# Hops joined in two halves, and three W2 pieces summed by a matrix of ones on TensorE

## The chip, the cores and the metric

One Trainium2 chip, all 8 cores, each with its own TensorE (PE), VectorE (DVE), ScalarE (ACT), GpSimd (POOL) and SyncE (SP). The metric is the device time of the slowest core in microseconds (us). Every core takes half of the 512 rows of one of the four graphs, and the whole feed-forward weights.

## The reference, cut to what matters

For each of four graphs, `x` is [512, 512] and `ctx_512` is [512, 128].

```python
adj = layernorm(x)
h   = gat(ctx, adj, W0, a_self0, a_neigh0, b0)     # 8 heads of 64
x   = x + gat(h, adj, W1, a_self1, a_neigh1, b1)
x   = x + ffn(layernorm(x), W1, W2)
# gat: softmax(leaky_relu(e) + -1e10 * (1 - adj)) @ feat + b, then elu
# ffn: bitlinear(silu(bitlinear(y, W1)), W2), 512 -> 2048 -> 512
# bitlinear: activations rounded to 8 bits by their row's largest magnitude,
#            weights to -1, 0, 1 times mean(abs(w)), taken over the whole matrix
```

The mask is so large that each row of the attention selects the column in which the row of `x` is largest. So the attention is a selection: each layer follows one edge ("a hop"), and the two layers together follow two. The feed-forward part cannot round a weight matrix before the mean of its magnitudes over all 1,048,576 elements is known, and this sum is a large part of the kernel's work.

## The kernel before, in words

Everything is written out by hand: five programs (`sync_program`, `gpsimd_program`, `tensor_program`, `scalar_program`, `vector_program`), one per engine, each a fixed list of calls whose order is the order in which the engine runs them. They are joined by semaphores alone. A call that waits holds up everything behind it on its engine.

The stages, in order of time:

1. **Hops.** SP issues four loads of `x_rows` (128 rows each), then `ctx`, `W0`, pieces of the first feed-forward matrix (`ff_raw`) and `W1` of the attention, then the rest of both feed-forward matrices; all of it goes through one queue. DVE finds each row's largest value (`largest`, L963), ACT marks the elements that are not it (`mark_not_top`, L831), PE transposes the first two blocks of 128 rows (`turn_rows`, L682), DVE turns them into selections (`first_hop`, L967), and PE multiplies the two hops (`join_hops`, L691: four row blocks r, and for each of them four column blocks c, 16 matmuls which accumulate over r). The join begins once both halves of `first_hop` are there, and its last quarter needs the fourth `mark_not_top`.
2. **Attention.** `select_ctx` (L700), `copy_yT` (L873), `gat_first` (L707), `exp_first` and `elu_first`, then `gat_second(0)` and `gat_second(1)` (L717), one for each half of the core's 256 rows. `exp_second`, `elu_second`, `add_attention`, `centre` and `round_x` give the rounded input of the feed-forward part.
3. **First feed-forward matmul.** The magnitudes of the first matrix are summed piece by piece by DVE and ACT (`sum_pieces`, L978 and L861), added over the partitions by a small matmul with a matrix of ones (`weight_total`, L737), and turned into a scale by DVE (`weight_scale`, L1014 to L1018). Then DVE and ACT round the pieces (L1023, L868), DVE clips them (`clip_block`, L1033), and PE computes `hidden` (L756). ACT applies the Silu (`silus`, L899), which takes a factor (`x_dequant`) that POOL computes behind `row_distances` (L595 to L607), a part of a proof that the selection is exact.
4. **Second feed-forward matmul.** Its matrix W2 is summed by DVE and ACT in nine parts, listed in `SUMS[1]`; DVE finds the largest of `hidden`; POOL and DVE round it (L650, L1057); PE transposes it (`turn_h`, L766) and ACT copies it (`copy_hT`, L905). `weight_total(1)` and `weight_scale(1)` give the scale; then W2 is rounded and clipped, PE multiplies (`project`, L778), DVE writes the result (L1063), and SP stores it in three parts.

PE's program also holds `keep_clock(n, bank)` calls: n matmuls of 128x512 bf16 whose result nobody reads. They stand in PE's order like any other work. Two of them matter here: 8 ahead of `turn_h(0)` and 10 behind it, both in front of `weight_total(1)`.

Of the kernel before, what the change touches and what calls it, by code (L numbers as in the profile page):

```python
# [7 lines left out]
I16 = mybir.dt.int16  # L8
ALU = mybir.AluOpType
# [6 lines left out]
P = 128  # L16
# [394 lines left out]
def one_neighbour(nc, A, wq, wdeq, ident, ident16, verdict, sb, pb, sem):  # L411
# [103 lines left out]
    def one(name):  # L515
        return sem("s_" + name)

    def each(name, n=OT):
# [15 lines left out]
    y_mm, yT_cp, h0_mm, e0, h0_done, g1_mm, e1, x2_done, xc_done, xsq_done, xstep, xdq_set = (one(n) for n in (  # L534
        "y_mm", "yT_cp", "h0_mm", "e0", "h0_done", "g1_mm", "e1", "x2_done", "xc_done", "xsq_done", "xstep", "xdq_set"))
    xq, xT, xqT_ready, hq = (one(n) for n in ("xq", "xT", "xqT", "hq"))
    h_dequantised = one("h_dequantised")
    f1, silu, hscale = each("f1_"), each("silu"), each("hscale")
    hTt, hqT_ready, hq_right = one("hTt"), one("hqT"), one("hq_right")
# [20 lines left out]
    def sync_program(sp):  # L560
# [20 lines left out]
        for n in range(2):  # L581
            part = slice(n * D // 2, (n + 1) * D // 2)
            sp.wait_ge(outr[1], n + 1)
            sp.dma_start(out_v[:, 1, part], res[:, 1, part]).then_inc(stored[1], 16)
        sp.wait_ge(verdict_ready, 1)

    def gpsimd_program(pool):
# [46 lines left out]
        def x_rstd(t):  # L634
            s = slice(t, t + 1)
            pool.wait_ge(xsq_done, t + 1)
            link(nc.gpsimd.tensor_scalar(xve[:, s], xss[:, s], 1.0 / D, EPS * D * D, ALU.mult, ALU.add))
            link(nc.gpsimd.tensor_tensor(xrs[:, s], xve[:, s], nhalf[:, 0:1], ALU.pow))  # L638

        def x_dequant(t):  # L640
            s = slice(t, t + 1)
            pool.wait_ge(scaled[0], 1)
            pool.wait_ge(xstep, t + 1)
            nc.gpsimd.tensor_scalar(xdq[:, s], xan[:, s], xrs[:, s], wdeq[:, 0:1], ALU.mult,  # L644
                                    ALU.mult).then_inc(xdq_set, 1)

        def round_h(t):
            pool.wait_ge(hscale[t], 1)
            width = FF // 2 if t else FF
            nc.gpsimd.tensor_scalar(h16[:, t, 0:width], hid[:, t, 0:width], ham[:, t, 2:3], ROUND16,  # L650
                                    ALU.mult, ALU.add).then_inc(hq, 1)
# [21 lines left out]
    def tensor_program(pe):  # L673
        def keep_clock(count, unused):

            for _ in range(count):
                nc.tensor.matmul(unused[:, 0:D], fill[:, 0:P], fill[:], start=True, stop=True)  # L677
# [7 lines left out]
        def join_hops():  # L685
            for r in range(RT):
# [45 lines left out]

        def weight_total(i):
# [26 lines left out]
        def turn_h(t):  # L760
            pe.wait_ge(hq, t + 1)
            if t:
                pe.wait_ge(hq_right, 1)
# [37 lines left out]
        turn_x(0)  # L801
        weight_total(0)
        keep_clock(8, quarter[3])
        hidden(0, range(0, FC))
        keep_clock(3, single[1])
        turn_x(1)
        keep_clock(3, single[1])
# [17 lines left out]
    def scalar_program(act):  # L825
# [87 lines left out]
        square_small(N_B0, 0, KD)  # L913
        square_small(N_A, KD, 4 * D // P)
        squares(0)
        both_hops(0)
        both_hops(2)
        squares(1)
        squares(2)
        copy_yT()  # L920
        squares(3)
        for c in range(KD):
            exp_first(c)
        square_w0()
        square_w1(0)
        square_w1(1)
        exp_second(0)
# [14 lines left out]
        sum_pieces(1, 2)  # L942
        silus(1, 0, 2)
        silus(1, 2, 2)
        sum_pieces(1, 4)
        sum_pieces(1, 5)
        sum_pieces(1, 6)
        sum_pieces(1, 7)
# [6 lines left out]
        act.wait_ge(warmed, 2)  # L955
        act.wait_ge(verdict_ready, 1)

    def vector_program(dve):
# [52 lines left out]

        def weight_scale(i):
            dve.wait_ge(wtotal[i], 1)
            link(nc.vector.tensor_reduce(wsum[:, i:i + 1], ps_total[:, V_TOTAL[i]:V_TOTAL[i] + len(SUMS[i])], AX.X,  # L1014
                                         ALU.add))
# [26 lines left out]

        def hidden_max(t, n, first, count):
# [9 lines left out]

        def round_h(t):

            dve.wait_ge(hscale[t], 1)
            nc.vector.tensor_scalar(h16[:, t, FF // 2:], hid[:, t, FF // 2:], ham[:, t, 2:3], ROUND16,  # L1057
                                    ALU.mult, ALU.add).then_inc(hq_right, 1)
# [56 lines left out]
        sum_pieces(0, 3)  # L1115
# [3 lines left out]
        round_x(0)  # L1119
        sum_pieces(0, 6)  # L1120
# [4 lines left out]
        round_piece(0, 3)  # L1125
        clip_block(0)
# [9 lines left out]
        sum_pieces(1, 1)  # L1136
        hidden_max(0, 1, 2, 2)
        scale_h(0, 2)
        sum_pieces(1, 3)
# [3 lines left out]
        round_h(1)  # L1143
        sum_pieces(1, 8)
# [23 lines left out]
def attention_and_feed_forward(nc, A):  # L1168
    with ExitStack() as ctx:
# [12 lines left out]
        with ExitStack() as c:  # L1182
# [4 lines left out]
            nc.sync.wait_ge(stored[1], 32)  # L1187
# [66 lines left out]
```

## Time and profile before

| | |
|---|---|
| median of 3 runs | 65.52 us (65.46 to 65.87) |
| the profiled execution's own time | 65.51 us |
| its span, slowest core (core 0) | 63.6 us |
| spans of all cores | 61.3 to 63.6 us |
| PE busy | 50.6 us (80%) |
| DVE busy | 45.6 us (72%) |
| ACT busy | 42.9 us (67%) |
| POOL busy | 18.9 us (30%) |
| moved by DMA | 11.64 MB |

The span runs from the first to the last instruction of one core; the time is that of the slowest core with what lies around it, 1.9 us here. PE's busy share counts the `keep_clock` matmuls.

### The profile page before, as it was taken

The numbers are of one execution on the slowest core, as the hardware profiler recorded it, in microseconds if no ns is written. First come the engines' busy times: TensorE is split into PE (matmuls) and PEld (weight loads), VectorE is DVE, ScalarE is ACT, GpSimd is POOL, SyncE is SP. The second block draws the span as 40 slices with busy tenths as digits, with TensorE's granted clock in tenths as the row PEclk, the third lists the DMA queues.
The fourth block names the chain that finished last, engine by engine and source line by source line (L and its number), as shares of the span: only waits on it lengthen the run. The fifth ranks groups of instructions, "written<-read, shape, count | busy, mean of one in ns | idle before, by whom it ended". The sixth has DMA issues, their size and how long they took to land.

```text
span 63.6 us, 814 instructions; the slowest of 8 cores (61.3 to 63.6 us)
## 1 busy us (share of the span) xinstructions
PE 50.6 (80%) x228; PEld 23.6 (37%) x228; DVE 45.6 (72%) x97; ACT 42.9 (67%) x75; POOL 18.9 (30%) x39
## 2 busy tenths in 40 slices
PE   0799679999799999965748876799999979999200
PEld 0234135765654234323222422344564714334000
DVE  3240870059789989993999999999797987993700
ACT  1731296067899799279999099976999999950000
POOL 4200033000130000288989800269048500600000
PEclk9999996579999999999999999999999999999975
DMA  0795989999999999999999820000000000000361
GB/s 0 185 254 124 309 303 355 304 355 332 304 360 317 331 342 344 355 309 345 340 332 359 314 76 0 0 0 0 0 0 0 0 0 10 0 0 0 108 213 34
DMA packets 4186, 11.64 MB, mean 183 GB/s; under 512 B 465, under 2 KB 721, under 8 KB 4178
## 3 DMA queue, kind: packets, MB, share of 16 engines
q1 hardware_dynamic: 4176, 11.55, 56.5%
q8 instruction: 3, 0.05, 0.3%
q14 instruction: 5, 0.04, 0.3%
q10 hardware_dynamic: 2, 0.00, 0.0%
HBM read 11.02 MB, written 0.52 MB: 181 GB/s over the span
## 4 chain that ended last, share of the span: by engine, by line
PE 38%; ACT 21%; POOL 14%; DVE 13%; issue 7%; DVEq 1%; ACTq 0%; POOLq 0%
PE bank_pair L677 7%; ACT w2q L861 7%; PE bank_pair L756 6%; PE bank L717 6%; PE bank_pair L691 5%; ACT hidden L899 5%; PE bank L778 4%; ACT hqT L905 3%; PE bank L700 3%; PE bank_pair L707 3%; POOL x_dequant L644 3%; ACT w2q L868 3%; POOL far L605 2%; DVE w2q L1023 2%; POOL x_rstd L638 2%
## 5 line engine op out<-in xcount | busy, mean ns | idle before, releaser
L978 DVE TENSOR_REDUCE w_sums<-ff_raw 128x1 f32<-128x1024 f32 (+1 forms) x9 | 9.6, 1090 | 0.0
L756 PE MATMUL bank_pair<-w1q,xqT 128*128 128x512 bf16 x32 | 7.6, 379 | 2.3 <-issue 1.7
L677 PE MATMUL bank_pair<-clock_fill 128*128 128x512 bf16 x22 | 7.6, 497 | 2.1 <-DVE clock_fill L1099 2.1
L677 PE MATMUL bank<-clock_fill 128*128 128x512 bf16 x34 | 8.5, 379 | 0.0
L778 PE MATMUL bank<-w2q,hqT 128*128 128x512 bf16 x32 | 7.8, 380 | 0.5 <-DVE w2q L1040 0.3
L717 PE MATMUL bank<-w,hT 128*128 128x512 f32 x16 | 7.4, 603 | 0.0
L899 ACT ACTIVATE hidden<-bank_pair,x_dequant 128x1024 f32<-128x1024 f32 x4 | 4.4, 1114 | 2.6 <-POOL x_dequant L644 2.0
L861 ACT ACTIVATE w2q<-ff_raw 128x1024 bf16<-128x1024 f32 (+1 forms) x6 | 5.9, 978 | 0.0
L756 PEld LDWEIGHTS bank_pair<-w1q,xqT 128*128 128x128 bf16 x32 | 2.8, 97 | 7.0 <-issue 3.1
L831 ACT ACTIVATE not_largest<-x_rows,top 128x512 f16<-128x512 f32 x4 | 2.7, 714 | 4.0 <-DVE top L963 4.0
L1045 DVE TENSOR_REDUCE h_block_max<-hidden 128x1 f32<-128x1024 f32 x4 | 4.9, 1213 | 0.4 <-ACT hidden L899 0.4
L778 PEld LDWEIGHTS bank<-w2q,hqT 128*128 128x128 bf16 x32 | 2.9, 97 | 5.1 <-DVE w2q L1040 2.1
L677 PEld LDWEIGHTS bank_pair<-clock_fill 128*128 128x128 bf16 x22 | 2.4, 124 | 5.7 <-issue 3.0
L650 POOL TENSOR_SCALAR h_rounded<-hidden,h_absmax 128x2048 f16<-128x2048 f32 (+1 forms) x2 | 3.7, 1826 | 2.9 <-DVE h_absmax L1052 2.9
L677 PEld LDWEIGHTS bank<-clock_fill 128*128 128x128 bf16 x34 | 3.2, 100 | 3.4 <-issue 0.6
L868 ACT ACTIVATE w2q<-ff_raw,w_scale 128x1024 int16<-128x1024 f32 x4 | 4.5, 1150 | 0.0
L717 PEld LDWEIGHTS bank<-w,hT 128*128 128x128 f32 x16 | 2.9, 189 | 4.0 <-issue 3.9
L868 ACT ACTIVATE w1q<-ff_raw,w_scale 128x1024 int16<-128x1024 f32 x4 | 4.3, 1132 | 0.0
L1040 DVE TENSOR_SCALAR w2q<-w2q 128x1024 bf16<-128x1024 int16 (+1 forms) x9 | 3.4, 396 | 0.8 <-ACT w2q L868 0.7
L905 ACT ACTIVATE hqT<-bank_pair 128x1024 bf16<-128x1024 f16 x4 | 4.0, 1014 | 0.0
L972 DVE TENSOR_SCALAR both_hops<-bank_pair 128x256 f32<-128x256 f32 x2 | 0.8, 420 | 4.3 <-PE bank_pair L691 4.3
L595 POOL TENSOR_SCALAR far<-top 128x1 f32<-128x1 f32 x4 | 1.1, 297 | 8.6 <-DVE x_rounded L1010 8.6
(107 smaller groups left out, 91.2 us busy)
## 6 DMA issues: line engine op xcount, KB each, us to landing
ff_raw<-in_ff SPq DMA_DIRECT2D x14, 512.0 KB, 15.7
x_rows<-in_x SPq DMA_DIRECT2D x4, 256.0 KB, 4.3
w<-in_w SPq DMA_DIRECT2D x2, 512.0 KB, 10.3
ff_raw<-in_ff SPq DMA_DIRECT2D x4, 256.0 KB, 16.0
ctx_b_a<-in_ctx SPq DMA_DIRECT2D x1, 266.0 KB, 6.2
w<-in_w SPq DMA_DIRECT2D x1, 256.0 KB, 6.8
out<-result SPq DMA_DIRECT2D x1, 256.0 KB, 2.7
out<-result SPq DMA_DIRECT2D x2, 128.0 KB, 2.7
```

The lines of the kernel that those rows point to most:

```text
L650: nc.gpsimd.tensor_scalar(h16[:, t, 0:width], hid[:, t, 0:width], ham[:, t, 2:3], ROUND16, ALU.mult, ALU.add).then_inc(hq, 1)
L677: nc.tensor.matmul(unused[:, 0:D], fill[:, 0:P], fill[:], start=True, stop=True)
L717: last = nc.tensor.matmul(ps_g[t][:], hT[:, c, t * P:(t + 1) * P], w1[:, c, :], start=False, stop=(c == KD - 1))
L756: last = nc.tensor.matmul(ps_1[f], xqT[:, t, kc, :], w1q[:, f, kc, :], start=(kc == 0), stop=(kc == KD - 1))
L778: last = nc.tensor.matmul(ps_out[t][:], hqT[:, t, kc, :], w2q[:, kc, :], start=(n == 0), stop=(kc == sum(PROJECT[-1]) - 1))
L861: nc.scalar.activation(halves(wq, i, first, count), halves(raw, i, first, count), ACT.Abs, accum_out=wsums[:, i, n:n + 1]).then_inc(summed ...
L868: nc.scalar.activation(piece(wint, i, j), piece(raw, i, j), ACT.Copy, scale=wscale[:, i:i + 1]).then_inc(rounded[i]["act"], 2)
L899: nc.scalar.activation(hid[:, t, first * D:(first + count) * D], pair[first // 2][:, at:at + count * D], ACT.Silu, scale=xdq[:, t:t + 1]). ...
L905: nc.scalar.activation(hqT[:, t, h:h + HK].rearrange("p c n -> p (c n)"), ps_h[t][:, h * P:(h + HK) * P], ACT.Copy, bias=-ROUND16).then_in ...
L978: nc.vector.tensor_reduce(wsums[:, i, n:n + 1], halves(raw, i, first, count), AX.X, ALU.add, apply_absolute_value=True).then_inc(summed[i] ...
L1040: nc.vector.tensor_scalar(halves(wq, 1, first, count), halves(wint, 1, first, count), -1.0, 1.0, ALU.max, ALU.min).then_inc(wq_done[1], 1)
L1045: link.add(nc.vector.tensor_reduce(hmx[:, t, n:n + 1], hid[:, t, first * D:(first + count) * D], AX.X, ALU.max, apply_absolute_value=True))
```

## The change

The change does seven things.

- **The join in two halves.** DVE runs `largest(1)` ahead of `first_hop(0)`, and both `first_hop` calls ahead of `largest(2)` and `largest(3)`. PE runs one `keep_clock` matmul fewer, both `turn_rows` next to each other, the first two row blocks of the join, then `bias_second(0)` and 2 `keep_clock` matmuls, then the other two row blocks. Two waits of PE for `x_in` go.
- **ACT's order.** The small squares and some squares move behind the hops or the exponentials; `exp_second(0)` moves ahead of `square_w1(1)`; the table load for Silu and `sum_pieces(0, 7)` move ahead of `copy_xT(0)`.
- **DVE's order.** `sum_pieces(0, 3)` moves behind `round_x(0)`.
- **The factor for Silu.** POOL computes `x_rstd(0)` ahead of `row_distances`, without the wait for `xq`; DVE multiplies the first factor (`first_dequant`), behind two `round_piece` calls; the second stays on POOL.
- **Three W2 pieces by PE.** `SUMS[1]` keeps six parts, five on ACT and one on DVE. For pieces 1, 3 and 5 (128x1024 each) DVE clears the sign bits (`w2_magnitude`) into buffers that are free by then, and PE adds each of them with 4 matmuls of 128x256 f32 against the matrix of ones, 12 in all, into 256 columns of the bank of totals. `weight_scale(1)` reduces 262 columns where it reduced 9. The 8 `keep_clock` matmuls ahead of `turn_h(0)` become the 12 of `add_magnitudes`, and the 10 behind it become 8.
- **Rounding of `hidden`.** POOL rounds the whole of the second half (2048 columns); DVE's share of it (1024 columns, `round_h(1)`, L1057) goes.
- **The last store.** ACT issues the last of the three stores, which SP issued.

```diff
     SUMS = [...
-            [("act", 0, 2), ("dve", 2, 2), ("act", 4, 2), ("dve", 6, 2), ("act", 8, 2), ("act", 10, 2), ("act", 12, 2),
-             ("act", 14, 1), ("dve", 15, 1)]]
+            [("act", 0, 2), ("act", 4, 2), ("act", 8, 2), ("act", 12, 2), ("act", 14, 1), ("dve", 15, 1)]]
+    MAGNITUDES = (1, 3, 5)
+    V_ADDED = V_TOTAL[1] + len(SUMS[1])
+    ADDED = D // 2
+    magnitude = [t[:].rearrange("p c n -> p (c n)") for t in (CT, E0, hT)]
...
+        def add_magnitudes(n):
+            pe.wait_ge(magnitudes, n + 1)
+            parts = 2 * D // ADDED
+            for k in range(parts):
+                nc.tensor.matmul(ps_total[:, V_ADDED:V_ADDED + ADDED], ones[:], magnitude[n][:, k * ADDED:(k + 1) * ADDED],
+                                 start=(n == k == 0), stop=(n == len(MAGNITUDES) - 1 and k == parts - 1))
...
+        def w2_magnitude(n):
+            wait_loaded(dve, 1, 2 * MAGNITUDES[n], 2)
+            nc.vector.tensor_scalar(magnitude[n].bitcast(I32), piece(raw, 1, MAGNITUDES[n]).bitcast(I32),
+                                    0x7FFFFFFF, None, ALU.bitwise_and).then_inc(magnitudes, 1)
...
+        def first_dequant():
+            dve.wait_ge(xrs_set, 1)
+            nc.vector.tensor_scalar(xdq[:, 0:1], xan[:, 0:1], xrs[:, 0:1], wdeq[:, 0:1], ALU.mult,
+                                    ALU.mult).then_inc(xdq_set, 1)
... (POOL)
         farthest_context()
-        pool.wait_ge(xq, 1)
+        x_rstd(0)
         row_distances()
-        x_rstd(0)
-        x_dequant(0)
         x_rstd(1)
-        x_dequant(1)
+        x_dequant()
... (PE)
-        keep_clock(9, quarter[3])
+        keep_clock(8, quarter[3])
         turn_rows(0)
-        pe.wait_ge(x_in[1], 16)
+        turn_rows(1)
         keep_clock(3, quarter[3])
-        turn_rows(1)
+        join_hops(range(0, 2))
         bias_second(0)
-        pe.wait_ge(x_in[RT - 1], 16)
-        keep_clock(2, quarter[3])
-        join_hops()
+        keep_clock(2, single[0])
+        join_hops(range(2, RT))
...
         turn_x(0)
+        pe.wait_ge(ff_in[0][6], 16)
+        keep_clock(4, single[1])
         weight_total(0)
...
         verdict_rows()
+        add_magnitudes(0)
+        add_magnitudes(1)
+        add_magnitudes(2)
+        turn_h(0)
         keep_clock(8, single[0])
-        turn_h(0)
-        keep_clock(10, single[0])
         weight_total(1)
... (ACT)
         exp_second(1)
-        copy_xT(0)
-        sum_pieces(0, 7)
         act.wait_ge(warmed, 1)
         warm(ACT.Silu)
+        sum_pieces(0, 7)
+        copy_xT(0)
... (DVE)
         largest(0)
+        largest(1)
         first_hop(0)
-        largest(1)
+        first_hop(1)
         largest(2)
         largest(3)
-        first_hop(1)
...
-        sum_pieces(1, 1)
+        w2_magnitude(0)
         hidden_max(0, 1, 2, 2)
         scale_h(0, 2)
-        sum_pieces(1, 3)
+        w2_magnitude(1)
+        w2_magnitude(2)
         hidden_max(1, 0, 0, 2)
         hidden_max(1, 1, 2, 2)
         scale_h(1, 2)
-        round_h(1)
-        sum_pieces(1, 8)
+        sum_pieces(1, 5)
```

## Rows read from the trace of the kernel before

**Rows 1.** The page's head.

```profile
span 63.6 us, 814 instructions; the slowest of 8 cores (61.3 to 63.6 us)
```

**Rows 2.** The view of all cores: span and mean granted TensorE clock.

```profile
core 0: 63.6 us, clock 0.955
core 2: 61.9 us, clock 1.000
```

**Rows 3.** Core 0's timelines of ACT and PE: start us, us, engine, line, operation.

```profile
7.61 1.95 ACT L831 ACTIVATE not_largest<-x_rows,top 128x512 f16<-128x512 f32 x3 [2.63 <-DVE top L963]
...
10.27 3.52 PE L691 MATMUL bank_pair<-first_hop,not_largest 128*128 128x256 f16 x16
16.34 1.97 PE L707 MATMUL bank_pair<-yT,w 128*128 128x256 f32 x8 [0.55 <-ACT yT L873]
18.59 3.67 PE L717 MATMUL bank<-w,hT 128*128 128x512 f32 x8
29.32 0.39 PE L737 MATMUL bank<-w_sums,ones 128*128 128x9 f32 x2 [1.30 <-ACT w1q L861]
```

**Rows 4.** Core 0 by stretches: window, length, PE busy, granted clock, DMA share, GB/s.

```profile
11.00:12.00 1.00, 1.00 (x7) 0.50 1.02 291
```

**Rows 5.** Core 2's timelines of PE, DVE and ACT.

```profile
10.21 1.91 PE L691 MATMUL bank_pair<-first_hop,not_largest 128*128 128x256 f16 x16
12.36 1.97 PE L700 MATMUL bank<-both_hops,ctx_b_a 128*128 128x256 f32 x8 [0.24 <-ACT both_hops L835]
14.56 1.22 DVE L978 TENSOR_REDUCE w_sums<-ff_raw 128x1 f32<-128x1024 f32 x1 [0.52 <-DMA ff_raw<-in_ff]
16.29 0.28 DVE L984 TENSOR_SCALAR elu_exp_first<-elu_exp_first 128x256 f32<-128x256 f32 x1
25.63 0.69 ACT L881 ACTIVATE elu_exp_second<-bank,neg_one 128x512 f32<-128x512 f32 x1
27.97 0.39 PE L737 MATMUL bank<-w_sums,ones 128*128 128x9 f32 x2 [1.30 <-ACT w1q L861]
```

**Rows 6.** Core 0's timeline of ACT.

```profile
29.29 1.28 ACT L827 ACT_TABLE_LOAD   x1
30.69 4.25 ACT L868 ACTIVATE w1q<-ff_raw,w_scale 128x1024 int16<-128x1024 f32 x4
36.48 2.12 ACT L899 ACTIVATE hidden<-bank_pair,x_dequant 128x1024 f32<-128x1024 f32 x2 [1.53 <-POOL x_dequant L644]
```

**Rows 7.** Core 0's timeline of PE in front of the second scale.

```profile
43.73 0.19 PE L729 MATMUL bank<-norms,ones 128*1 128x5 f32 x2
44.07 1.89 PE L677 MATMUL bank<-clock_fill 128*128 128x512 bf16 x8
45.80 1.06 PE L766 MATMUL bank_pair<-ident,h_rounded 128*128 128x128 f16 x16
46.69 2.32 PE L677 MATMUL bank<-clock_fill 128*128 128x512 bf16 x10
48.85 0.35 PE L737 MATMUL bank<-w_sums,ones 128*128 128x9 f32 x2
```

**Rows 8.** Core 0's timelines of ACT and DVE around the second scale and behind it.

```profile
48.06 0.62 ACT L861 ACTIVATE w2q<-ff_raw 128x512 bf16<-128x512 f32 x1
48.67 1.92 ACT L905 ACTIVATE hqT<-bank_pair 128x1024 bf16<-128x1024 f16 x2
33.77 0.74 DVE L1023 TENSOR_SCALAR w1q<-ff_raw,w_scale 128x1024 int16<-128x1024 f32 x1
49.24 0.17 DVE L1014 TENSOR_REDUCE w_sum<-bank 128x1 f32<-128x9 f32 x1 [0.36 <-PE bank L737]
51.65 0.43 DVE L1040 TENSOR_SCALAR w2q<-w2q 128x1024 bf16<-128x1024 int16 x1 [0.27 <-ACT w2q L868]
53.60 0.43 DVE L1040 TENSOR_SCALAR w2q<-w2q 128x1024 bf16<-128x1024 int16 x1 [0.40 <-ACT w2q L868]
```

**Rows 9.** Core 0's timeline of SP at the end.

```profile
59.82 1.44 SPq L584 DMA_DIRECT2D out<-result  x2
```

More of the change, by code:

```diff
@@ L533, in one_neighbour @@
     ct_act, ct_dve = one("ct_act"), one("ct_dve")
-    y_mm, yT_cp, h0_mm, e0, h0_done, g1_mm, e1, x2_done, xc_done, xsq_done, xstep, xdq_set = (one(n) for n in (
-        "y_mm", "yT_cp", "h0_mm", "e0", "h0_done", "g1_mm", "e1", "x2_done", "xc_done", "xsq_done", "xstep", "xdq_set"))
+    y_mm, yT_cp, h0_mm, e0, h0_done, g1_mm, e1, x2_done, xc_done, xsq_done, xstep, xrs_set, xdq_set = (one(n) for n in (
+        "y_mm", "yT_cp", "h0_mm", "e0", "h0_done", "g1_mm", "e1", "x2_done", "xc_done", "xsq_done", "xstep", "xrs_set", "xdq_set"))
     xq, xT, xqT_ready, hq = (one(n) for n in ("xq", "xT", "xqT", "hq"))
-    h_dequantised = one("h_dequantised")
+    h_dequantised, magnitudes = one("h_dequantised"), one("magnitudes")
     f1, silu, hscale = each("f1_"), each("silu"), each("hscale")
-    hTt, hqT_ready, hq_right = one("hTt"), one("hqT"), one("hq_right")
+    hTt, hqT_ready = one("hTt"), one("hqT")
     f2, outr, stored = (each(n) for n in ("f2_", "outr", "stored"))
@@ L580, in sync_program @@
         sp.dma_start(out_v[:, 0, :], res[:, 0, :]).then_inc(stored[0], 16)
[L581 to L584, printed above, removed]
+        sp.wait_ge(outr[1], 1)
+        sp.dma_start(out_v[:, 1, 0:D // 2], res[:, 1, 0:D // 2]).then_inc(stored[1], 16)
         sp.wait_ge(verdict_ready, 1)
@@ L637, in x_rstd, with x_dequant @@
             link(nc.gpsimd.tensor_scalar(xve[:, s], xss[:, s], 1.0 / D, EPS * D * D, ALU.mult, ALU.add))
[L638 to L644, printed above, removed]
+            nc.gpsimd.tensor_tensor(xrs[:, s], xve[:, s], nhalf[:, 0:1], ALU.pow).then_inc(xrs_set, 1)
+        def x_dequant():
+            pool.wait_ge(xrs_set, OT)
+            pool.wait_ge(xdq_set, 1)
+            pool.wait_ge(xstep, OT)
+            nc.gpsimd.tensor_scalar(xdq[:, 1:2], xan[:, 1:2], xrs[:, 1:2], wdeq[:, 0:1], ALU.mult,
                                     ALU.mult).then_inc(xdq_set, 1)
@@ L648, in round_h @@
             pool.wait_ge(hscale[t], 1)
-            width = FF // 2 if t else FF
-            nc.gpsimd.tensor_scalar(h16[:, t, 0:width], hid[:, t, 0:width], ham[:, t, 2:3], ROUND16,
+            nc.gpsimd.tensor_scalar(h16[:, t, :], hid[:, t, :], ham[:, t, 2:3], ROUND16,
                                     ALU.mult, ALU.add).then_inc(hq, 1)
@@ L683, in turn_rows, with join_hops @@
             last.then_inc(turned, 1)
-        def join_hops():
-            for r in range(RT):
+        def join_hops(rows):
+            for r in rows:
                 pe.wait_ge(not_top, r + 1)
@@ L917, in scalar_program @@
         both_hops(2)
+        square_small(N_B0, 0, KD)
+        square_small(N_A, KD, 4 * D // P)
         squares(1)
+        copy_yT()
         squares(2)
-        copy_yT()
-        squares(3)
         for c in range(KD):
             exp_first(c)
+        squares(3)
         square_w0()
         square_w1(0)
+        exp_second(0)
         square_w1(1)
-        exp_second(0)
         sum_pieces(0, 4)
@@ L941, in scalar_program @@
         square_x2(1)
-        sum_pieces(1, 2)
+        sum_pieces(1, 1)
         silus(1, 0, 2)
         silus(1, 2, 2)
+        sum_pieces(1, 2)
+        sum_pieces(1, 3)
         sum_pieces(1, 4)
-        sum_pieces(1, 5)
-        sum_pieces(1, 6)
-        sum_pieces(1, 7)
         copy_hT(0, range(2))
@@ L1119, in vector_program @@
         round_x(0)
+        sum_pieces(0, 3)
         sum_pieces(0, 6)
@@ L1125, in vector_program @@
         round_piece(0, 3)
+        first_dequant()
         clip_block(0)
```

22 lines of the change are left out of this document (8 added, 14 removed).

## The prediction

> **What bounds the kernel now.** I read the view of all cores first, because the slowest core sets the time. Core 0 spans 63.6 us at a mean granted clock of 0.955, core 2 61.9 us at 1.000 [rows 1, 2]. The view by stretches puts the difference in the join of the hops: from 11 to 12 us core 0 has a granted clock of 0.50, the 1.2 GHz level [rows 4]. Its 16 join matmuls take 3.52 us and core 2's 1.91 us [rows 3, 5]. Everything behind the join on core 0 is about 1.5 us late.
>
> The timelines then show three waits behind it. Up to 28 us the loads are close: on core 2 DVE idles 0.52 us for the second piece of the first matrix, and its next work of the attention starts at 16.29 [rows 5]. From 29 to 44 us the chain of waits runs through POOL's factor for Silu: ACT waits 1.53 us for it [rows 6]. In front of the second scale two things end together: ACT's last W2 sum runs from 48.06 with 0.61 us to the next start, and PE's 10 `keep_clock` matmuls end at 48.85, where `weight_total(1)` starts [rows 7, 8]. What is put into PE's list between 43.73 and 48.85 therefore delays the second scale at once, unless other work goes. From the scale to the end DVE's rounding and PE's projection lie beside each other, and the stores end it.
>
> **The change part by part.** I take `weight_total(0)` and `weight_total(1)` as marks.
>
> (a) *Up to weight_total(0).* The join can now start when both `first_hop` are there; only its second half needs the fourth mark of ACT, which ends at 9.56 [rows 3] and moves little: DVE still runs four `largest` and two `first_hop`, and the fourth load sets the last one. The small squares that ACT leaves behind were in front of nothing then. So the second half starts near 9.5. On core 2 the join's start to `select_ctx` was 2.15 us for 16 matmuls at the full clock; 8 fewer take 0.95 us less, so `select_ctx` starts near 10.7. It started at 12.36 on core 2 and at 13.79 on core 0 (10.27 + 3.52) [rows 3, 5]. The first half, the bias and two `keep_clock` lie beside ACT's and DVE's marks. I expect the full clock, since PE has more to do and less to wait for than before; the price of a fall is a rival below.
>
> How much of these 3.1 us arrives? From 13.79 to `weight_total(0)` core 0 took 15.53 us (29.32) [rows 3]. Moved whole, this gives 26.2 us, and the table load that now stands in front of `sum_pieces(0, 7)` adds to it: the load costs 1.40 us (30.69 - 29.29) [rows 6], and a copy and ACT's wait for PE, of about 1.0 us together, go behind, so 26.7 us. This is the lower end. The upper end is core 2: its DVE waited for a load at 14.56, and 1.73 us later began `elu_first` (16.29); its ACT, with the loads it waits for, reached `exp_second(1)` at 25.63. No reordering makes data land earlier, so this core keeps about 25.63 + 0.69 + 1.40 + 0.61 = 28.33 us, where it had 27.97 [rows 5, 6, 8]. The slowest of eight cores decides, so I take 28.1, near the upper end: **-1.2 us** against core 0's 29.32. `sum_pieces(0, 3)` behind `round_x(0)` costs nothing: ACT's sums end later than DVE's.
>
> (b) *From there to verdict_rows at 43.73* [rows 7]. POOL's factor is no longer waited for: `x_rstd(0)` runs as soon as the squares are there, several us ahead. But the first Silu needs two blocks of `hidden`, and DVE's round and clip calls set those; the extra `first_dequant` (one column, by the small operations near 0.2 us) stands in front of the first clip. The second Silu started at about 37.5 (two in 2.12 us from 36.48 [rows 6]), right behind the first; its own blocks of `hidden` end little before that, and now 0.2 us later. What goes is at most the wait; what comes at most 0.6 us, if the factor's 0.2 and a later scale both tell. I take **-0.1 us**, so the gain on POOL is almost all absorbed by DVE's clips.
>
> (c) *verdict_rows to weight_total(1).* Before, 48.85 - 43.73 = 5.12 us. After: verdict 0.34 (44.07 - 43.73), 12 matmuls of 128x256 f32, `turn_h(0)` 0.89 (46.69 - 45.80), 8 `keep_clock` 1.73 (45.80 - 44.07) [rows 7]. The nearest row for the 12 is `gat_first`: 4 such matmuls, shown as 8 instructions, in 1.97 us with the tail of the last; the 512-column form has 8 in 3.67 us [rows 3]. Half a 512-column one is 0.229 us, a 256-column one with tail 0.246. I take 0.225 per instruction, 24 of them, 5.4 us (5.2 to 5.9). Sum: 0.34 + 5.4 + 0.89 + 1.73 = 8.36, **+3.24 us**. Nothing covers it. DVE's three sign clears (a 128x1024 tensor_scalar took 0.74 us [rows 8]; a reduction took 1.22 [rows 5], which bounds a slow form) end about as hidden(1) does, and the second and third have another 1.8 and 3.6 us. ACT loses a sum of about 1.04 us and DVE the half rounding, but both would now wait for PE. POOL's rounding of 2048 columns for 1024, and its start beside DVE's clears, have over 3 us of room before `turn_h` needs them.
>
> (d) *The scale.* The reduction of 262 columns for 9: 0.17 us for 9 [rows 8]; 253 more at about 1 ns, as 1024 in 1.22 us less the fixed part [rows 5], **+0.27 us** (0.2 to 0.4).
>
> (e) *Scale to the last matmul.* ACT's copies of the first `turn_h` (1.92 us from 48.67 [rows 8]) stood in front of its first rounding; now they are over before the scale, since `turn_h(0)` is 2.6 us ahead of `weight_total(1)`. ACT's roundings come about 0.7 us earlier, and DVE's two idles of 0.27 and 0.40 us for them go [rows 8]: **-0.6 us** (0 to -0.8); DVE's own list is the bound then.
>
> (f) *The stores.* SP issued the last two in 1.44 us [rows 9]; now ACT issues the last beside SP. It saves at most one issue, 0.72 us, and the result's second half ends later than the first: **-0.3 us** (0 to -0.6).
>
> Sum: -1.2 - 0.1 + 3.24 + 0.27 - 0.6 - 0.3 = +1.31 us on the profiled execution's 65.51 us: **66.8 us**. The runs shown have a median of 65.52, so it stands for them too. With (a) from 26.7 to 28.3 at the slowest core, (c) from 5.2 to 5.9 and the others' ends, this case reaches from 66.0 to 67.7.
>
> **The rivals.** *The ones matmuls are cheap.* If each of the 12 went as one instruction of 0.216 us, they cost 2.6 us and the sum is 64.0 us, faster. It decides from 4.1 us for the twelve (0.34 each). For it: the same weights stay for all 12. Against: every f32 matmul of the trace shows twice as many instructions as calls, those with the matrix of ones too (`w_sums`, x2 for one call [rows 3, 7]).
>
> *Data does not bind.* If the loads land early enough on all cores, `weight_total(0)` is at 26.7 and the sum 65.4 us, within 1%. For it: they depend on eight cores' traffic and core 0 showed no such wait in its rows. Against: the wait on core 2 [rows 5].
>
> *The clock falls again,* in the join or while PE waits for `elu_first`, which a load now holds. Core 0 had the fall and core 2 had not; it cost 1.6 us (3.52 - 1.91) [rows 3, 5] where it lay; behind the load's wait all of it counts, 68.3 us. For it: PE now has nothing between `gat_first` and `gat_second` for about 1 us. Against: core 2's PE idled 1.30 us in front of `weight_total(0)` and its mean clock is 1.000 all the same [rows 2, 5].
>
> *The table load drains.* The row shows 1.40 us from the load to the next rounding [rows 6]. The Trainium skill (ScalarE: Activation LUTs, What ACT_TABLE_LOAD costs) adds a drain of about the load's length to every switch, 2.66 us together; with that the moved load would hold the first scale 1.26 us longer. In the terms of the rows: as much again as the load's 1.28 us in front of `weight_total(0)` gives 68.1 us. The trace has the next work 0.1 us behind the load, which speaks against it.
>
> **How the numbers follow.** The main case 0.55, the cheap matmuls 0.12, the data that does not bind 0.17, the clock 0.13, the drain 0.03. The forecast is the main case's 66.8 us. The range goes from 65.3 to 68.3: it takes in the main case, the data case and most of the clock's, and leaves out the cheap matmuls and the rest. About 1%, or 0.65 us, is what a measurement here can tell from no change. Faster by more: 0.12 (the cheap matmuls). Within 1% (64.9 to 66.2): 0.17 and 0.07 from the main case's low end, 0.24. Slower: 0.64.
>
> **What would show it.** Right: `select_ctx` near 10.7 us with a granted clock of 1.00; `weight_total(0)` near 28 on the slowest core; no wait of `hidden` for a factor; 24 instructions of about 0.225 us between `verdict_rows` and `turn_h(0)`, ACT and DVE idle there, and `weight_total(1)` over 8 us behind `verdict_rows`. It would be wrong if those instructions are 12 or take under 0.17 us, if (a) gives 2.5 us or more, or if the last stage shortens by over 1 us.

## The result, and the profile after

The changed kernel took 67.37 us (median of 4 runs, 66.99 to 67.98). On the same chip the kernel before took 65.69 us (65.46 to 65.99, 4 runs). The ratio is 1.030, with a 95% interval of 1.016 to 1.043: slower by about 3%, and by 1.6% at the least. (Ratios here and below are formed without executions in which one half of the chip ran at a lower clock, so a ratio can lie below that of the two medians.) The forecast was 66.8 us, in a range of 65.3 to 68.3.

The profiled execution took 67.29 us. Its span is 65.4 us against 63.6 [rows 1], so 1.8 us are to be found. The first view is that of all cores: span, and mean granted clock.

```profile
core 0: 65.0 us, clock 0.981
core 1: 65.3 us, clock 0.977
core 2: 65.4 us, clock 0.990
core 3: 64.7 us, clock 0.995
core 4: 65.2 us, clock 0.989
core 5: 65.2 us, clock 0.994
core 6: 64.4 us, clock 1.000
core 7: 64.3 us, clock 0.994
```

Before, the cores spread from 61.3 to 63.6 us [rows 1, 2]; now they lie within 1.1 us. All of them are slow, and none has a clock below 0.977. The view of core 2 by stretches (window, length, PE, PE's weight loads, DVE, ACT, POOL busy with their instructions, granted clock, DMA share, GB/s) has the full clock in the join and in the long stretch behind it. It also shows what the second scale now waits for.

```profile
9.00:13.00 4.00, 3.49 (x19) 2.33 (x18) 1.78 (x3) 3.05 (x12) 1.03 (x1) 1.00 0.99 326
42.20:50.30 8.10, 8.05 (x52) 6.50 (x53) 3.69 (x10) 5.30 (x9) 4.58 (x7) 1.00 0.01 2
```

In the 8.1 us from 42.20 on PE is busy for 8.05; ACT, the next, is busy for 5.3 (PE's own weight loads, 6.50, overlap its matmuls). Core 2's timeline of PE (start, length, engine, line, operation) says with what; these rows answer to [rows 3, 5, 7].

```profile
9.48 1.04 PE L694 MATMUL bank_pair<-first_hop,not_largest 128*128 128x256 f16 x8
10.76 1.97 PE L703 MATMUL bank<-both_hops,ctx_b_a 128*128 128x256 f32 x8 [0.24 <-ACT both_hops L847]
...
16.51 3.67 PE L720 MATMUL bank<-w,hT 128*128 128x512 f32 x8 [0.83 <-DVE hT L998]
...
27.94 0.39 PE L748 MATMUL bank<-w_sums,ones 128*128 128x9 f32 x2 [1.13 <-ACT w1q L873]
...
42.19 0.19 PE L732 MATMUL bank<-norms,ones 128*1 128x5 f32 x2
...
42.52 1.89 PE L741 MATMUL bank<-both_hops,ones 128*128 128x256 f32 x8
44.25 1.89 PE L741 MATMUL bank<-elu_exp_first,ones 128*128 128x256 f32 x8
45.98 1.89 PE L741 MATMUL bank<-hT,ones 128*128 128x256 f32 x8
47.71 1.06 PE L775 MATMUL bank_pair<-ident,h_rounded 128*128 128x128 f16 x16
48.81 1.68 PE L680 MATMUL bank<-clock_fill 128*128 128x512 bf16 x7
50.33 0.28 PE L748 MATMUL bank<-w_sums,ones 128*128 128x6 f32 x2
```

The twelve sums appear as 24 instructions from 42.52 to 47.71: 5.19 us. ACT and DVE wait for what comes behind them. The timelines of ACT and DVE, with the idle time ahead of a row in brackets:

```profile
48.80 1.94 ACT L917 ACTIVATE hqT<-bank_pair 128x1024 bf16<-128x1024 f16 x2 [2.62 <-PE bank_pair L775]
```

```profile
50.65 0.43 DVE L1033 TENSOR_REDUCE w_sum<-bank 128x1 f32<-128x262 f32 x1 [4.12 <-PE bank L748]
```

Last come the stores: what is stored, the queue that issued it, how many, KB, and the median time from issue to landing. First core 2 of the changed kernel, then core 0 of the kernel before.

```profile
out<-result SPq DMA_DIRECT2D x1, 256.0 KB, 2.5
out<-result SPq DMA_DIRECT2D x1, 128.0 KB, 2.6
out<-result ACTq DMA_DIRECT2D x1, 128.0 KB, 3.9
```

```profile
out<-result SPq DMA_DIRECT2D x1, 256.0 KB, 2.7
out<-result SPq DMA_DIRECT2D x2, 128.0 KB, 2.7
```

The median of the last two was 2.7 us before; now the last one takes 3.9. In the table each stretch is a difference between two marks of the slowest core: before core 0 [rows 3, 7, 9], after core 2.

| stretch | before | after | difference | forecast |
|---|---|---|---|---|
| (a) to `weight_total(0)` | 29.32 | 27.94 | -1.38 | -1.2 |
| (b) to `verdict_rows` | 14.41 | 14.25 | -0.16 | -0.1 |
| (c) to `weight_total(1)` | 5.12 | 8.14 | +3.02 | +3.24 |
| (d) to the first rounding of W2 | 0.98 | 1.17 | +0.19 | +0.27 |
| (e) to the end of the last matmul | 9.43 | 8.85 | -0.58 | -0.6 |
| (f) to the end of the span: the tail | 4.37 | 5.04 | +0.67 | -0.3 |
| sum | 63.6 | 65.4 | +1.8 | +1.3 |

(c), (d) and (e) differ by at most 0.02 us between the eight cores of either profile, so they can be read to 0.05 us. (a) is another matter, since the slowest core changed. Four cores of the kernel before (1, 2, 4 and 6) had no fall of the clock in the join, and their `weight_total(0)` started at 27.20 to 27.97 us; on the same cores it now starts at 27.32 to 27.94. So the whole gain in (a) is that of the four cores that had the fall.

### The profile page after: what moved, and what is told of

The parts are those of the page before. It is cut to its first block, busy times and chain, and to the rows that moved or that the text cites. A ratio compares the mean times of both kernels' runs of the same rounds, so it can differ in the third digit from the quotient of the medians.

```text
span 65.4 us, 839 instructions; the slowest of 8 cores (64.3 to 65.4 us)
## 1 busy us (share of the span) xinstructions
PE 51.6 (79%) x241; PEld 26.4 (40%) x245; DVE 45.1 (69%) x98; ACT 42.1 (64%) x73; POOL 20.9 (32%) x38
## 3 DMA queue, kind: packets, MB, share of 16 engines
q1 hardware_dynamic: 4032, 11.42, 55.9%
## 4 chain that ended last, share of the span: by engine, by line
PE 25%; DMA 22%; ACT 14%; SPq 12%; DVE 10%; issue 9%; DVEq 1%; ACTq 0%
DMA ff_raw<-in_ff 22%; PE bank_pair L767 8%; PE bank L741 8%; SPq L572 4%; PE bank L787 4%; SPq L581 4%; ACT w2q L880 3%; DVE w1q L1051 3%; PE bank L680 3%; SPq L575 3%; DVE w2q L1041 2%; ACT L839 2%; ACT hidden L911 2%; ACT hqT L917 2%; DVE w1q L1041 2%
## 5 line engine op out<-in xcount | busy, mean ns | idle before, releaser
L991 DVE TENSOR_REDUCE w_sums<-ff_raw 128x1 f32<-128x1024 f32 (+1 forms) x7 | 7.3, 1060 | 1.6 <-DMA ff_raw<-in_ff 1.5
L680 PE MATMUL bank_pair<-clock_fill 128*128 128x512 bf16 x19 | 6.3, 484 | 2.1 <-DVE clock_fill L1116 2.1
L787 PE MATMUL bank<-w2q,hqT 128*128 128x512 bf16 x31 | 7.3, 380 | 0.6 <-DVE w2q L1058 0.3
L680 PE MATMUL bank<-clock_fill 128*128 128x512 bf16 x28 | 7.3, 380 | 0.1
L655 POOL TENSOR_SCALAR h_rounded<-hidden,h_absmax 128x2048 f16<-128x2048 f32 x2 | 4.8, 2410 | 2.0 <-DVE h_absmax L1075 2.0
L873 ACT ACTIVATE w2q<-ff_raw 128x1024 bf16<-128x1024 f32 (+1 forms) x5 | 4.8, 961 | 0.0
L611 POOL TENSOR_SCALAR far<-far 128x1 f32<-128x1 f32 x1 | 4.4, 4432 | 0.1
L976 DVE MAX8 top<-x_rows 128x8 f32<-128x512 f32 x4 | 2.8, 695 | 2.2 <-DMA x_rows<-in_x 2.2
L680 PEld LDWEIGHTS bank<-clock_fill 128*128 128x128 bf16 x30 | 2.7, 100 | 3.4 <-issue 1.3
## 6 DMA issues: line engine op xcount, KB each, us to landing
w<-in_w SPq DMA_DIRECT2D x2, 512.0 KB, 10.6
```

The costliest lines, as they stand in the source:

```text
L655: nc.gpsimd.tensor_scalar(h16[:, t, :], hid[:, t, :], ham[:, t, 2:3], ROUND16, ALU.mult, ALU.add).then_inc(hq, 1)
L787: last = nc.tensor.matmul(ps_out[t][:], hqT[:, t, kc, :], w2q[:, kc, :], start=(n == 0), stop=(kc == sum(PROJECT[-1]) - 1))
L873: nc.scalar.activation(halves(wq, i, first, count), halves(raw, i, first, count), ACT.Abs, accum_out=wsums[:, i, n:n + 1]).then_inc(summed ...
L991: nc.vector.tensor_reduce(wsums[:, i, n:n + 1], halves(raw, i, first, count), AX.X, ALU.add, apply_absolute_value=True).then_inc(summed[i] ...
```

## The experiments

Three questions were open. Is the W2 part the whole loss, and what of it is the price of a product? What limits (a)? And why did the tail grow? The first answer to the third was wrong, and the later runs were chosen by that.

**a_store_sp**: the changed kernel with its last store back on SP.

```diff
-        act.wait_ge(outr[1], 2)
-        act.dma_start(out_v[:, 1, D // 2:], res[:, 1, D // 2:])...
+        for n in range(2): sp.wait_ge(outr[1], n + 1); sp.dma_start(...)
```

> The changed kernel with the last store issued by SP again, behind the other half of the same rows. Theory (a store issued by ACT lands later: 3.9 us from issue to landing against 2.6 to 2.7 for SP's): the last store starts about 0.4 us later but lands in 2.7 us, so the end comes 0.7 us earlier, about 66.6 us where the changed kernel has 67.4. Rival (the tail is longer because two stores of 128 KB share the DMA engines, whoever issues them): no change, 67.4 us.

Measured: 68.05 us, ratio 1.029 (1.021 to 1.036), as the rival had it. The tails of the eight cores are 4.58 to 5.15 us, with a mean of 4.96 where the changed kernel has 4.86. Its two last stores show, on core 2:

```profile
out<-result SPq DMA_DIRECT2D x2, 128.0 KB, 3.0
```

The median of the two is 3.0 us, where core 0 of the kernel before had 2.7 for the same two. Who issues the last store makes no difference to the tail; the theory that blamed ACT's issue falls.

**a_no_ones**: the changed kernel with the W2 part undone (no clears, no `add_magnitudes`, `SUMS[1]`, the order of `turn_h` and the rounding by DVE as before). **b_ones**: the kernel before with the W2 part alone. **b_halves**: the kernel before with the join in halves alone.

```diff
 a_no_ones, behind verdict_rows on PE
-        add_magnitudes(0)
-        add_magnitudes(1)
-        add_magnitudes(2)
-        turn_h(0)
         keep_clock(8, single[0])
+        turn_h(0)
+        keep_clock(10, single[0])
```

> The changed kernel with the part on W2 undone: nine sums by DVE and ACT, 8 and 10 keep_clock matmuls, a reduction of 9 columns, DVE's half rounding. Theory (the 12 matmuls with the matrix of ones stand uncovered in front of the second scale): weight_total(1) comes 3.0 us earlier against the first scale, the reduction 0.2 us shorter, the last stage 0.6 us longer; 67.4 - 2.6 = 64.8 us, faster than the kernel before by about 0.8 us. Rival (the join's gain was never worth anything and the loss is spread over the second half): 65.7 us or more.

> The kernel before with only the part on W2 (signs cleared by DVE, 12 matmuls with the matrix of ones, POOL's whole rounding, 8 keep_clock behind turn_h(0)). Theory (the parts add up): verdict_rows to weight_total(1) 8.14 us where 5.12, the scale 0.19 us longer, the last stage 0.58 us shorter; +2.6 us, ratio 1.04. Rival (the loss came only because the other parts moved work in front of it): under +1.5 us.

> The kernel before with only the join in two halves (and the orders of DVE and ACT that go with it). Theory (the join starts 2.5 to 3 us earlier and at the full clock, and the loads then hold DVE): select_ctx at 10.7 to 11.6 us on every core, gat_second(0) at 16.0 to 16.6 us, weight_total(0) 1.2 to 1.5 us earlier than on the slowest core of before; the end of the matmuls as much earlier, and of that up to 0.7 us lost again in the stores, because all cores store at the same time: 64.6 to 65.0 us, ratio 0.985. Rival (the stores' longer tail comes from something else in the change): tail 4.3 us, ratio 0.975.

Measured. a_no_ones: 65.64 us, ratio 0.997 (0.989 to 1.005). The 64.8 us of the theory were missed, and the time is the rival's: without the W2 part all the rest of the change gains 0.3%, which can't be told from no change. Stretches (c), (d), (e) are 5.12, 0.98 and 9.43, to the hundredth those of before, so undoing the W2 part takes back 2.63 us. b_ones: 68.75 us, ratio 1.037 (1.022 to 1.051), with 8.14, 1.17 and 8.85, to the hundredth those of the changed kernel. In both kernels the W2 part adds 2.63 us, so the rival's view of the loss, that it is spread over the second half, falls. b_halves: median 67.29 us (65.86 to 68.15, 6 runs), too scattered for a verdict; its profile took 66.18. `select_ctx` starts at 10.6 to 12.0 us on its cores, `weight_total(0)` at 27.5 to 28.8, and the mean tail is 4.63 us, where the theory had up to 0.7 us more than before and the rival 4.3. On core 5 the granted clock falls to 0.50, the 1.2 GHz level, in the next stretch: PE is busy throughout, and (b) takes 15.75 us in place of 14.4.

```profile
32.00:34.00 2.00, 1.96 (x5) 0.73 (x6) 2.00 (x4) 2.00 (x3) 1.25 (x1) 0.50 0.96 342
34.00:36.00 2.00, 2.00 (x6) 0.73 (x5) 1.97 (x5) 0.45 (x2) 0.00 (x0) 0.50 1.00 341
36.00:38.00 2.00, 2.00 (x9) 0.70 (x7) 1.86 (x6) 0.85 (x1) 0.00 (x0) 0.72 0.82 284
```

So the fall that [rows 4] show in the join is gone from there, but on single cores a fall can come later. a_no_ones also shows what the tail depends on. Its core 0 was 4 us late by itself. Core 1's last store, then core 3's:

```profile
out<-result ACTq DMA_DIRECT2D x1, 128.0 KB, 3.1
```

```profile
out<-result ACTq DMA_DIRECT2D x1, 128.0 KB, 3.9
```

Cores 0 and 1 end their matmuls 4.58 us apart and have tails of 4.28 and 4.15. The other three pairs (2 and 3, 4 and 5, 6 and 7) end 0.10 to 0.29 us apart and have 4.89 to 5.15. From here on the theory for (f) was: the stores of two neighbouring cores that leave together hold one another up.

**a_no_fill8**: the changed kernel without the 8 `keep_clock` between `turn_h(0)` and `weight_total(1)`.

```diff
         turn_h(0)
-        keep_clock(8, single[0])
         weight_total(1)
```

> The changed kernel without the 8 keep_clock matmuls between turn_h(0) and weight_total(1). Theory (PE's list is the bound from verdict_rows to the second scale): weight_total(1) 1.5 us earlier, of which about 0.7 us goes to ACT's copies that now end behind the scale: 66.6 us. Rival (the scale waits for something else, or the clock falls without them): 67.4 us or more, with a granted clock of 0.50 in the projection.

Measured: ratio 1.020 (1.013 to 1.027), median 68.81. On the six cores that keep the full clock behind 25 us, (c) is 6.41 (-1.73, where 1.5 was expected), (d) 1.23, but (e) 9.59 (+0.74): ACT's two copies of 1.94 us now stand in front of its first rounding again. Net -0.93 us against the changed kernel's stretches. Of what is cut ahead of the scale, some 45% comes back (0.80 of 1.73) behind it.

**a_piece_late**: the changed kernel with DVE's second W1 sum behind `elu_first`.

```diff
-        sum_pieces(0, 1)
         ... elu_first ...
+        sum_pieces(0, 1)
```

> The changed kernel with DVE's sum of the second piece of the first matrix, which waits for its load until about 13.8 us, moved behind elu_first. Theory (later loads bind as well, at ACT's fourth and fifth sums and the table load behind them): gat_second(0) starts 0.5 to 0.8 us earlier but weight_total(0) moves by less than 0.3 us; same time as the changed kernel, ratio 1.03. Rival (this one wait is what eats the join's gain): weight_total(0) 0.8 us earlier, ratio 1.015.

Measured: 68.5 us, ratio 1.039 (1.030 to 1.047). `gat_second(0)` starts at 15.6 to 16.7 us (before the edit 16.0 to 16.6), yet `weight_total(0)` at 27.5 to 28.7 (27.3 to 27.9), no earlier. On core 3 ACT and DVE wait for data further back:

```profile
24.08 1.06 ACT L873 ACTIVATE w1q<-ff_raw 128x1024 bf16<-128x1024 f32 x1 [0.99 <-DMA ff_raw<-in_ff]
```

```profile
27.20 0.69 DVE L991 TENSOR_REDUCE w_sums<-ff_raw 128x1 f32<-128x512 f32 x1 [0.62 <-DMA ff_raw<-in_ff]
```

A wait for the loads that is taken away at 13 us stands again between 21.6 and 27.2: on all eight cores ACT waits for a load there, 0.34 to 1.28 us in all. So the loads limit (a) once the attention starts early.

They are not the only limit in the changed kernel. From `gat_second(0)` to `weight_total(0)` the kernel before took 10.73 or 10.74 us on seven of its cores. The changed kernel takes 11.25 to 11.30 on five and 11.42 to 11.46 on three, and core 0, with 11.26, waits for no load in this stretch. About 0.5 us of the gain goes there into the new orders of ACT and DVE, and at most 0.2 us more into loads.

**a_f16b**: the changed kernel with the magnitudes written as f16, by an operation with two inputs, and f16 ones. (a_f16, the same with an absolute maximum as the operation, gave no time and shows nothing.)

```diff
-            nc.vector.tensor_scalar(magnitude[n].bitcast(I32), piece(...).bitcast(I32), 0x7FFFFFFF, None, ALU.bitwise_and)
+            nc.vector.scalar_tensor_tensor(out=magnitude[n], in0=piece(...), scalar=-1.0, in1=piece(...),
+                                           op0=ALU.mult, op1=ALU.max)
```

> The changed kernel with the three magnitudes written by DVE as f16 (the larger of -w and w, an operation with two inputs, about 1.2 us each where the sign clear took 0.67) and added against a matrix of ones in f16; the 12 matmuls keep number and shape. Theory (the f32 form of the 12 matmuls is the loss): they take 0.11 us each as one instruction, 1.3 us together where 5.2; DVE's last sum then sets weight_total(1), about 4.9 us behind verdict_rows where it was 8.14; 3.2 us less, 64.2 us beside a kernel before of 65.7, ratio about 0.98. Rival (POOL's rounding of 2048 columns or DVE holds turn_h(0) and the scale anyway): less than 1.5 us gained, ratio 1.005 or more.

Measured: 65.83 us, ratio 0.997 (0.992 to 1.003): the whole kernel is level with the one before. (c), (d) and (e) together are 15.70 us, where the changed kernel has 18.16 and the kernel before 15.53, so 2.46 of the 2.63 us are gone. This lies between the theory's 0.98 and the rival's 1.005. The timeline of PE, core 2, and the row of POOL on which it waits:

```profile
43.72 0.60 PE L742 MATMUL bank<-both_hops,ones 128*128 128x256 f16 x4
44.16 0.60 PE L742 MATMUL bank<-elu_exp_first,ones 128*128 128x256 f16 x4
44.67 0.61 PE L742 MATMUL bank<-hT,ones 128*128 128x256 f16 x4
46.43 1.07 PE L776 MATMUL bank_pair<-ident,h_rounded 128*128 128x128 f16 x16 [1.15 <-POOL h_rounded L656]
...
42.45 3.92 POOL L656 TENSOR_SCALAR h_rounded<-hidden,h_absmax 128x2048 f16<-128x2048 f32 x1 [0.66 <-DVE h_absmax L1077]
```

Now one instruction per product and 0.44 us from group to group, where f32 took 1.73. But (c) is 5.68 us and not the 4.9 that was expected: `turn_h(0)` waits 1.15 us for POOL's rounding, which takes 3.92 us; the rival had that wait right, though not its size. It took 2.85 beside the clears in the changed kernel, and the second `round_h` takes 1.97 in both.

**c_mixed**: first magnitude by the clear and f32 products, the other two in f16, and 2 `keep_clock` in place of 8. **c_mixed_load**: the same, with the table load behind `copy_xT(0)` and `sum_pieces(0, 7)` again.

```diff
 c_mixed
-        keep_clock(8, single[0])
+        keep_clock(2, single[0])
 c_mixed_load
+        copy_xT(0)
+        sum_pieces(0, 7)
         warm(ACT.Silu)
-        sum_pieces(0, 7)
-        copy_xT(0)
```

> The changed kernel with the first W2 piece cleared and summed in f32 as it stands there, the second and third magnitudes written as f16 by one operation with two inputs and summed with a matrix of f16 ones, and 2 keep_clock products in place of 8 behind turn_h(0). Theory (the 3.0 us of the stage are two passes of each f32 product plus, in the f16 kernel, PE's 1.15 us of waiting for POOL's round_h(0)): four f32 products 1.73 us and eight f16 ones 0.9 us end before round_h(0) does; from verdict_rows to weight_total(1) about 4.1 to 4.6 us, against 5.68 with all f16 and 8.14 in the changed kernel; ACT's copies give back 0.3 to 0.6 us in the last stage. Time about 64.9 us, ratio about 0.98. Rival (POOL is still the wait, as DVE's operations with two inputs slow round_h): verdict_rows to weight_total(1) 5.2 us or more, ratio about 0.995.

> The same as c_mixed, with ScalarE's table load put back behind copy_xT(0) and the sum of pieces 0 to 7, where the kernel before has it. Theory (the table load stands on the path of the join: in the changed kernel ACT begins it 1.4 us ahead of the next work): weight_total(0) comes 0.3 to 0.5 us earlier than in c_mixed, ratio about 0.975. Rival (VectorE's pieces or the loads end last at the join, whatever ACT does): weight_total(0) at 27.3 to 27.9 us as in the changed kernel, no difference from c_mixed.

Measured. c_mixed: 64.92 us against 66.20, ratio 0.974 (0.967 to 0.980). (c) is 4.27, (d) 1.23, (e) 9.15: 3.51 us less than the changed kernel. PE in front of the second scale, core 0 of c_mixed_load:

```profile
43.52 1.89 PE L743 MATMUL bank<-both_hops,ones 128*128 128x256 f32 x8
45.25 0.60 PE L743 MATMUL bank<-elu_exp_first,ones 128*128 128x256 f16 x4
45.68 0.60 PE L743 MATMUL bank<-hT,ones 128*128 128x256 f16 x4
46.12 1.06 PE L777 MATMUL bank_pair<-ident,h_rounded 128*128 128x128 f16 x16
47.01 0.59 PE L682 MATMUL bank<-clock_fill 128*128 128x512 bf16 x2
47.45 0.36 PE L750 MATMUL bank<-w_sums,ones 128*128 128x6 f32 x2
```

No wait is left: the slower f32 sums stand where POOL is not done anyway (its rounding ends at 45.64 us on this core). c_mixed_load: 64.39 us, ratio 0.972 (0.968 to 0.976), faster than both kernels. Its distance to c_mixed is within the intervals. From `gat_second(0)` to `weight_total(0)` the median core took 11.11 us, with c_mixed 11.26: the table load in front was worth 0.15 us, not 0.3 to 0.5. The rival had the reason: with the load out of the way, `weight_total(0)` waits for DVE's sums on all eight cores. Core 1:

```profile
27.42 0.36 PE L750 MATMUL bank<-w_sums,ones 128*128 128x9 f32 x2 [0.79 <-DVE w_sums L993]
```

**d_before_mixed**: the kernel before with this cheaper W2 part alone, the join in one piece.

> The kernel before with the W2 part alone in its cheaper form (first magnitude f32, the other two f16, 2 keep_clock products behind turn_h(0)); the join is left in one piece, as before. If the parts add up: verdict_rows to weight_total(1) 4.27 us (before 5.12), then 1.24 to the first rounding (0.98), 9.15 from there to the last product (9.43): 0.87 us less than before, ratio 0.985 to 0.99, and the join in two halves is worth the rest down to the 0.972 of both together. Rival (in the cheap version the join in halves is worth nothing, as its gain goes into neighbours' stores that collide): ratio 0.97 to 0.975 here too.

Measured: 65.71 us against 66.11, ratio 0.992 (0.986 to 0.997); (c) 4.33 on seven of the cores, (d) 1.28, (e) 9.18, together 0.74 us less than before, where 0.87 was expected. The rival's 0.97 to 0.975 falls. Up to the 0.974 of c_mixed the rest of the change (the join in halves, the orders of ACT and DVE, the factor for Silu, the last store) is then worth 1.8%. Against that stands a_no_ones, where the same rest alone gave 0.3% (-0.5 to 1.1). The intervals of the three ratios leave room for about 1% in both, and the cause of the difference stays open.

No run takes the `keep_clock` matmuls alone out of the kernel before. There little could come of it: ACT's last W2 sum runs to about 48.7 us, and `weight_total(1)` starts at 48.85 [rows 7, 8].

**c_no_store0** and **d_before_no_store0**: the changed kernel and the kernel before, each without the first of its three stores.

```diff
-        sp.wait_ge(outr[0], 1)
-        sp.dma_start(out_v[:, 0, :], res[:, 0, :]).then_inc(stored[0], 16)
```

> The changed kernel without the store of the first 128 rows of a core's output (that quarter of the output is left out). In the changed kernel all eight cores end their matmuls within 0.6 us of one another, the last store lands 3.8 us after its issue and the tail from the last matmul to the end of the span is 4.5 to 5.2 us; in the kernel before neighbours ended 1.2 to 2.0 us apart and the tails were 4.0 to 4.3. Theory (stores of neighbouring cores that leave together get in each other's way): with half of the stores gone ahead of the last ones, the last store lands in 3.0 us or less, the tail is about 4.3, and the time is 0.6 to 0.7 us under that of the changed kernel, ratio to the kernel before about 1.02. Rival (the landing does not depend on traffic): the last store still takes 3.8 to 4 us, the tail is about 5, ratio about 1.03.

> The kernel before without the store of the first 128 rows of a core's output (that quarter of the output is left out), the counterpart of the same cut in the changed kernel, whose tails went from a mean of 4.88 us to one of 3.99 over the eight cores. Theory (in the changed kernel the neighbours' stores, which leave together, hold one another up): before, where neighbours end 1.2 to 2.0 us apart, there is less to win, and the tails fall from 4.0 to 4.3 us to about 3.8, by 0.4 or less. Rival (a core's first store holds up its own last one, whatever the neighbour does): the tails fall by 0.9 us here too, to about 3.3. Where two neighbours happen to end within 0.5 us, their tails should stand above the others' by the theory, and not by the rival.

Measured. The times of c_no_store0 (68.54 to 73.43 us) say nothing: in its profile core 1 alone needed 66.9 us, at a clock of 0.949. The tails can be read. In c_no_store0 they are 3.52 to 4.50 us, mean 3.98, where the changed kernel has 4.86: -0.88. (The expectations have 3.99 and 4.88, from spans rounded to 0.1 us.) The last store lands in 3.0 us on core 2, so the rival, a landing that does not depend on traffic, falls. Core 2's stores:

```profile
out<-result SPq DMA_DIRECT2D x1, 128.0 KB, 1.9
out<-result ACTq DMA_DIRECT2D x1, 128.0 KB, 3.0
```

In d_before_no_store0 (ratio 0.988, 0.980 to 0.997) the mean tail is 4.01 us, where the kernel before has 4.18: -0.17. Its two pairs that ended within 0.5 us of one another had a mean of 4.18, the other four cores 3.84, as the theory has it.

The two differences, -0.88 and -0.17, can't be set against each other as they stand, since the cores did not end as far apart as without the cut: in c_no_store0 the pairs ended 2.70, 0.71, 0.02 and 1.35 us apart, and its close pair had no longer tails (mean 4.01) than the two far ones (3.96). So all tails have to be sorted by distance. The middle column has those of all twelve profiles with three stores, 96 in number, the last one those of the two profiles without the first store, 16 in number. The distance is that between a core's last matmul and its neighbour's.

| distance to the neighbour | mean tail, three stores (cores) | without the first store (cores) |
|---|---|---|
| under 0.5 us | 4.92 us (52) | 4.12 us (6) |
| 0.5 to 1 us | 4.80 us (12) | 3.99 us (4) |
| 1 us and more | 4.29 us (32) | 3.88 us (6) |

The cut is worth 0.80 us where neighbours end together and 0.41 where they do not. So a core's own first store holds up its last one as well, as the rival said, and the neighbour comes on top of it; with six cores behind a mean that is no more than an indication. The middle column does not hang on who issues the last store: where ACT does, it is 4.93 against 4.38, where SP does, 4.90 against 4.24.

The correlation of tail and distance is -0.57 with the neighbour (0 with 1, 2 with 3, and so on), and -0.04 to -0.23 with the six other such pairings. One caution: no view has a common clock of two cores, so each core's end is counted from its own first instruction. In a_no_fill8 the granted clock of cores 4 and 5 fell to 0.81 at 25.8 and 26.0 us of their own spans, which speaks for starts close together.

Before, one core of every pair had the fall in the join (clocks of 0.955 and 1.000 in [rows 2], and the like on the other pairs), and neighbours ended 1.2 to 2.0 us apart. In the changed kernel the fall is gone, and with it the distance, which is now 0.10 to 0.41.

## Why the prediction was right, and where it was wrong

The sign and most of the size came out as worked out, because the one large term was priced from a row of the same form. That the total is less than 0.5 us too small (+1.8 for +1.3) is in part luck: one term missed by 1.0 us and the others took half of that back.

- **(a)** -1.38 for -1.2. `select_ctx` starts at 10.76 (forecast 10.7) with a clock of 1.00. On the other cores it starts at 10.54 to 11.57. `weight_total(0)` at 27.94 was placed near 28, and the reason given, core 2's waits for loads, is one part of it: DVE's wait for the second piece holds `gat_second(0)` by 0.83 us there. The other part is the table load ahead of ACT's last sum, which the prediction had at 0.4 us (1.40 less about 1.0) and which fits the 0.5 us that the stretch behind `gat_second(0)` grew by. That `sum_pieces(0, 3)` behind `round_x(0)` costs nothing holds only in this order; c_mixed_load waits for it.
- **(b)** -0.16 for -0.1. No Silu of the first rows waits for a factor any more; it waits for PE's `hidden`. The first Silu of the second rows still waits 0.43 us for POOL, as it did before.
- **(c)** +3.02 for +3.24. 24 instructions at 0.216 us, not 0.225: the row taken carried the tail of the last product, which counts once per group. POOL's rounding slowed beside the clears, from 1.97 to 2.85 us, and had room for it here; in a_f16b that room was gone.
- **(d)** +0.19 for +0.27: the reduction of 262 columns took 0.43 us. **(e)** -0.58 for -0.6, by the mechanism named; a_no_fill8 brings it back by bringing the copies back.
- **(f)** +0.67 for -0.3: **this step failed.** The prediction counted an issue saved on SP and took the landing as fixed. The last store is issued sooner, but its landing grew from 2.7 us (median of the last two) to 3.9. a_store_sp excludes the queue. The tails by distance point to neighbours whose stores meet; no run moves one neighbour alone on purpose, so this is a strong hint and not a proof. It makes the sum 1.0 us too small, of which (a) to (d) take back 0.5; the time stayed inside the range, but no rival had named this.

The rivals. The cheap matmuls fall: two instructions per f32 product (only f16 makes it one). Data that does not bind falls with 27.94 for the 26.7 that it needed, and with the waits of a_piece_late. The clock did not fall in the join or at the wait ahead of `gat_second(0)`; PE idles 0.83 us there and keeps 1.00. The drain falls: ACT's work before the load ends at 25.76 us on core 2, the load starts at 25.78, and the next work at 27.07, 1.29 us later. The Trainium skill (ScalarE: Activation LUTs, What ACT_TABLE_LOAD costs) gives 2.66 us for a switch with its drain; the measurement decides here.

What stays open: whether it is the memory that the neighbours share that delays the stores. The Trainium skill (HBM Reference, Specifications (TRN2)) has the two cores of a pair share one domain's bandwidth, which fits the pairing seen here, but at 512 KB a core no run separates it from another thing that they might share.

## What to carry to other kernels

A reduction moved to an idle engine is priced by the passes of its data type, and it is free only up to the point where that engine becomes what the next stage waits for: in f32 it cost 2.6 us; with two of the three pieces in f16 and the filler cut, the same idea gained 0.8%. A late clean-up on one core is paid out only as far as the others, the loads and the stores let it: sum the stages on several cores, and look at how far apart they end. Cutting a stage in front of a barrier gives back what the cut work had hidden, here some 45%. An order that costs nothing in one version can be the next limit once something else is moved away.

## What the runs showed of the hardware

- **The last store lands later where the neighbouring core stores too.** Tails of 4.92 us where the neighbour ends within 0.5 us, 4.29 where it ends 1 us or more away; single last stores landed in 3.9 us against 3.1 within one profile (a_no_ones). That the stores hold one another up is the reading that fits, not one that a run isolates.
- **POOL slows beside DVE.** The same rounding of 128x2048 took 1.97 us with neither beside it, 2.85 with DVE's sign clears beside it (0.67 us each), and 3.92 with DVE's two-input operations (1.22 us each). On two cores of a_no_fill8 (4 and 5) it started behind the clears, and took 1.97 there too. The Trainium skill (GPSIMD Engine Reference, Specifications) names DVE instructions with two inputs in SBUF, and those in a mode that uses two ports, as contending for the interfaces that POOL shares. For the first the rows agree, and give the price; that the clear runs in such a mode no row says.
- **The clear itself is cheap**: 128x1024 in 0.67 to 0.69 us, half of what the reduction that it replaces takes (1.22 [rows 5]).
